# Next image's norm and first fill moved into the preceding pass, step lengths' sums read later, and state sums in batches of four over four column strips

**Profiler page.** How to read it: one execution, slowest core, us unless ns; L and a number is a source line. 1 busy time by engine, 2 the same in 40 slices (tenths; PEclk the granted TensorE clock), 3 DMA queues, 4 the chain that set the end, 5 groups by cost and what they waited for, 6 DMA issues and landing times. The chain is left out here.

```text
span 3318.1 us, 60972 instructions
## 1 busy us (share of the span) xinstructions
PE 2745.2 (83%) x20064; PEld 1384.3 (42%) x20064; DVE 2732.5 (82%) x4350; ACT 1935.1 (58%) x4169; POOL 1813.3 (55%) x1620
## 2 busy tenths in 40 slices
PE   2878888888888888888888888889788888888855
PEld 1444535354352634435253453535345353533510
DVE  1358979888897988889888898988889798888987
ACT  1647475574747657475664747556474755747442
POOL 2116555564655556465555655556565555646576
PEclk8989899998989989899998999989898998989966
DMA  1123141422414142141423315152231414224131
GB/s 37 41 75 95 49 141 55 135 82 75 115 51 135 60 123 95 49 136 50 127 74 101 102 45 150 39 143 74 88 105 48 140 55 138 80 68 118 45 111 55
DMA packets 107438, 290.89 MB, mean 88 GB/s; under 512 B 26605, under 2 KB 28249, under 8 KB 107097
## 3 DMA queue, kind: packets, MB, share of 16 engines
q1 hardware_dynamic: 107096, 286.70, 28.9%
HBM read 181.83 MB, written 39.85 MB: 67 GB/s over the span
## 5 line engine op out<-in xcount | busy, mean ns | idle before, releaser
L782 POOL TENSOR_TENSOR hc<-hst,bcrep 128x512 f32<-128x512 f32 x768 | 1185.7, 1544 | 771.7 <-DVE hst L1292 751.2
L1341 PE MATMUL bank<-hc,sel 128*32 128x512 f32 x1536 | 441.9, 660 | 158.3 <-POOL hc L782 158.3
L1292 DVE TENSOR_TENSOR_SCAN hst<-dec,wr 128x512 f32<-128x512 f32 x320 | 501.9, 1569 | 49.1 <-ACT dec L993 30.4
L1279 DVE TENSOR_TENSOR wr<-durep,bcrep 128x512 f32<-128x512 f32 x768 | 514.0, 669 | 6.0 <-DMA bcrep<-bc_rows 6.0
L993 ACT ACTIVATE bank<-durep,aneg 128x512 f32<-128x512 f32 x304 | 209.1, 689 | 439.8 <-DVE hst L1292 380.0
L877 ACT ACTIVATE ssd<-bank,ncs 128x128 f32<-128x128 f32 x1536 | 439.2, 388 | 15.4 <-PE bank L1341 14.9
L993 ACT ACTIVATE dec<-durep,aneg 128x512 f32<-128x512 f32 x464 | 332.6, 730 | 111.8 <-DVE hst L1292 91.2
L1341 PE MATMUL bank<-xna,wt0a 128*128 128x128 f32 (+2 forms) x1024 | 317.0, 402 | 40.3 <-DVE xnb L1100 32.9
L1292 DVE TENSOR_TENSOR_SCAN hst<-bank,carry,wr 128x512 f32<-128x512 f32 x240 | 307.2, 1280 | 12.2 <-ACT bank L993 0.3
L1341 PE MATMUL bank<-ssd,wcv 64*32 64x512 f32 (+1 forms) x6144 | 311.6, 549 | 0.0
L1158 DVE TENSOR_TENSOR ssd<-ssd,bank 128x1536 f32<-128x1536 f32 x128 | 224.5, 1754 | 97.4 <-PE bank L1341 56.5
(11 more groups left out here) (194 smaller groups left out, 4862.7 us busy)
## 6 DMA issues: line engine op xcount, KB each, us to landing
durep<-scratch SPq DMA_DIRECT2D x192, 512.0 KB, 3.9
bcrep<-bc_rows SPq DMA_DIRECT2D x128, 512.0 KB, 4.5
ssd<-stage SPq DMA_DIRECT2D x384, 140.4 KB, 2.9
ssd<-bcst SPq DMA_DIRECT2D x128, 74.4 KB, 2.5
xa<-in_x_dram SPq DMA_DIRECT2D x16, 512.0 KB, 3.7
scratch<-u SPq DMA_DIRECT2D x32, 256.0 KB, 2.1
scratch<-delta SPq DMA_DIRECT2D x32, 256.0 KB, 2.4
out_dram<-x1a SPq DMA_DIRECT2D x16, 512.0 KB, 4.9
```

Source lines behind the costliest of these rows:

```text
L782: nc.gpsimd.tensor_tensor(hc[:, i % CRING, :], hst[:, i % HRING, :], bcrep[:, g, 1, :], ALU.mult).then_inc(hc_ready.sem, 1)
L1279: nc.vector.tensor_tensor(wr[:, i % WRING, :], durep[:, j % SLOTS_DU, 1, :], bcrep[:, g, 0, :], ALU.mult).then_inc(w_made.sem, 1)
L1292: nc.vector.tensor_tensor_scan(hst[:, i % HRING, :], decay_of(i), wr[:, i % WRING, :], carry[:, g:g + 1] if hf else 0.0, ALU.mult, ALU.add ...
L1341: return nc.tensor.matmul(out, lhsT, rhs, start=start, stop=stop, skip_group_check=True)
```

**Starting point.**

| quantity | before |
|---|---|
| median of 3 runs | 3322.52 us (3319.68 to 3328.58) |
| span of the profiled execution | 3318.1 us |
| PE busy | 2745.2 us (83%) |
| DVE (VectorE) busy | 2732.5 us (82%) |
| ACT (ScalarE) busy | 1935.1 us (58%) |
| POOL (GpSimd) busy | 1813.3 us (55%) |
| mean granted TensorE clock | 0.918 |

**Computes.**

```python
x = x + block0(groupnorm(x))    # Mamba-2 style
x = x + block1(groupnorm(x))    # Mamba-1 style

# block0: zxbcdt = seq @ in_proj_w.T;  xBC = silu(conv3x3_depthwise(xBC) + conv_b)
#   dt = softplus(dt + dt_bias);  dA_cs = cumsum(dt * A) inside each chunk of 128 tokens
#   y  = chunked scan(x, dt, A, B, C) + D * x;  out = (layernorm(y) * z) @ out_proj_w.T

# block1: x_in, delta, B, C = split(seq @ W_proj.T + b_proj);  delta = softplus(delta + dt_bias)
def step(h, inp):               # 192 channels x 16 states, 1024 steps
    d_t, x_t, b_t, c_t = inp
    h = exp(d_t[..., None] * A) * h + (d_t * x_t)[..., None] * b_t[:, None, :]
    return h, einsum('bdn,bn->bd', h, c_t)
#   out = (y + x_in * D) @ W_out.T + b_out
```

**Patch.** The norm of image b+2 and its first fill (tiles 0 and 1) are made in slots 46 and 47 of the pass before the one that used to make them in slot 0; image 0's are made before the first pass. The step lengths' sums are copied by VectorE at the end of slot 7 instead of the start of slot 6, and used on ScalarE in slot 7 and VectorE in slot 9. Sums over states are made in batches of 4 units instead of 2, and the ring `hc` has 8 places instead of 6. The narrow units go to strips 0 and 1 for even groups of states and to 2 and 3 for odd ones, in both halves; `y1b` is copied whole and the last product reads all its 128 rows, so that the two partial sums are added there. `ncs` and `dtu` share the memory of other tensors.

```diff
@@ -60,7 +60,7 @@
 
 SLOTS = UNITS
 FILLS = 8
-FILL_AT = (0, 0, 1, 1, 1, 1, 2, 2)
+FILL_AT = (None, None, 1, 1, 1, 1, 2, 2)
 FILL_COPY_AT = (0, 0, 1, 1, 2, 2, 3, 3)
 
 CONV_ORDER = (0, 3, 1, 2)
@@ -80,6 +80,8 @@
 PRE_AT = SSD_AT + 2 * (NCH - 1) + SSD_LAST
 P1_AT = (4, 5, 6, 7)
 EARLY_AT = 41
+NORM_AT, FILL0_AT = 46, 47
+CSUM_AT = 7
 
 END_AT = (38, 10)
 END_STEPS = 4
@@ -103,11 +105,11 @@
 OUT_AT = 19
 
 
-SLOTS_DU, DRING, WRING, HRING, CRING = 4, 3, 2, 3, 6
+SLOTS_DU, DRING, WRING, HRING, CRING = 4, 3, 2, 3, 8
 LEAD = 3
 
 
-BATCH = 2
+BATCH = 4
 BATCHES = UNITS // BATCH
 HALF_BATCHES = HU // BATCH
 WIDE = NG * WB
@@ -259,14 +261,14 @@
         dtx = sb("dtx", [P, NCH, NH])
         dte = sb("dte", [P, NCH, NH])
         dtl = sb("dtl", [P, NCH, NH])
-        dtu = sb("dtu", [P, NCH, NH])
         dt0 = sb("dt0", [P, NCH, NH])
         da0 = sb("da0", [P, NCH, NH])
         csum = sb("csum", [P, 2, NCH, NH])
         lndt = dtl
-        ncs = sb("ncs", [P, NCH, NH])
+        ncs = dtx
         cexp = sb("cexp", [P, 2, NCH, NH])
         wend = sb("wend", [P, NCH, NH])
+        dtu = wend
         state = sb("state", [P, DI])
         lst = sb("lst", [P, 2, 6])
         lmv = sb("lmv", [P, 2, 2])
@@ -898,7 +900,7 @@
                 for u, at in enumerate(CONV_AT):
                     if s == at + 1:
                         copy_conv(n, u)
-                if s == 6:
+                if s == CSUM_AT:
                     act.wait_ge(csum_ready.sem, csum_ready.at(n, 1))
                     nc.scalar.activation(lndt[:, :, :], lndt[:, :, :], ACT.Ln).then_inc(lndt_ready.sem, 1)
                     nc.scalar.activation(cexp[:, :, :, :], csum[:, :, :, :], ACT.Exp).then_inc(cexp_ready.sem, 1)
@@ -1000,9 +1002,8 @@
 
             def copy_rest(n, hf):
 
-                r = slice(hf * CB_, (hf + 1) * CB_)
                 act.wait_ge(y_sum_ps.sem, y_sum_ps.at(n, HALF_BATCHES * (hf + 1)))
-                nc.scalar.copy(y1b[r, :], bank[B_YSUM][r, :]).then_inc(y1_copied.sem, 1)
+                nc.scalar.copy(y1b[:, :], bank[B_YSUM][:, :]).then_inc(y1_copied.sem, 1)
 
             def finish(n, s, h, par):
 
@@ -1173,23 +1174,12 @@
 
             def first_block_soon(n, s, step, par, last, again):
 
-                if s == 0:
-                    if last:
-
-                        dve.wait_ge(p1_ps.sem, p1_ps.at(n - 1, K_ALL))
-                    normalise_groups(n, 0, xa[:, :], xb[:, :])
                 if s == 5:
                     dve.wait_ge(dtl_ready.sem, dtl_ready.at(n, 1))
                     step(softplus(dtx[:, :, :], dte[:, :, :], dtl[:, :, :], dtu[:, :, :], dt0[:, :, :], step))
                     nc.vector.tensor_tensor(da0[:, :, :], dt0[:, :, :], bc(aneg0[:, :].unsqueeze(1), [P, NCH, NH]),
                                             ALU.mult).then_inc(da_ready.sem, 1)
-                if s == 6:
-                    step(nc.vector.tensor_scalar(lndt[:, :, :], dt0[:, :, :], TINY, None, ALU.max))
-                    dve.wait_ge(cs_ps.sem, cs_ps.at(n, 1))
-                    step(nc.vector.tensor_copy(csum[:, :, :, :].rearrange("p a c h -> p (a c h)"),
-                                               bank[B_CSUM][:, 0:2 * NCH * NH]))
-                    nc.vector.tensor_tensor(wend[:, :, :], csum[:, 1, :, :], csum[:, 0, :, :], ALU.subtract).then_inc(csum_ready.sem, 1)
-                if s == 8:
+                if s == 9:
                     dve.wait_ge(lndt_ready.sem, lndt_ready.at(n, 1))
                     nc.vector.tensor_tensor(ncs[:, :, :], lndt[:, :, :], csum[:, 0, :, :], ALU.subtract).then_inc(ncs_ready.sem, 1)
                     dve.wait_ge(wexp_ready.sem, wexp_ready.at(n, 1))
@@ -1229,6 +1219,12 @@
                     for h in range(2):
                         nc.vector.tensor_scalar(dtt[(1 - h) * CB_:(1 - h) * CB_ + NH, :], bank[FILL_BANKS[(4 + h) % 3]][2 * NS:2 * NS + NH, :],
                                                 dtb[2 * NS:2 * NS + NH, :], None, ALU.add).then_inc(dtt_ready.sem, 1)
+                if s == CSUM_AT:
+                    step(nc.vector.tensor_scalar(lndt[:, :, :], dt0[:, :, :], TINY, None, ALU.max))
+                    dve.wait_ge(cs_ps.sem, cs_ps.at(n, 1))
+                    step(nc.vector.tensor_copy(csum[:, :, :, :].rearrange("p a c h -> p (a c h)"),
+                                               bank[B_CSUM][:, 0:2 * NCH * NH]))
+                    nc.vector.tensor_tensor(wend[:, :, :], csum[:, 1, :, :], csum[:, 0, :, :], ALU.subtract).then_inc(csum_ready.sem, 1)
                 c = chunk_at(s, 2)
                 if c >= 0:
                     attention(n, c)
@@ -1296,6 +1292,7 @@
             loaded_stats(0, early)
             group_deviation(0, 0, early)
             group_variance(0, 0)
+            normalise_groups(0, 0, xa[:, :], xb[:, :])
 
             def run(b, par, scan, end, first, more):
                 step = Steps(dve, dve_steps, b + 1)
@@ -1304,6 +1301,10 @@
                 for s in range(SLOTS if scan or first else END_AT[1] + END_STEPS):
                     if first:
                         first_block_soon(b + 1, s, step, 1 - par, scan, end)
+                    if more and s == NORM_AT:
+
+                        dve.wait_ge(p1_ps.sem, p1_ps.at(b + 1, K_ALL))
+                        normalise_groups(b + 2, 0, xa[:, :], xb[:, :])
                     if s == 0:
                         if end:
                             scan_unit(b - 1, UNITS - 1, False)
@@ -1516,8 +1517,6 @@
             def first_block(n, s, again):
                 for k, at in enumerate(FILL_AT):
                     if s == at:
-                        if k == 0 and again is not None:
-                            pe.wait_ge(p1_copied.sem, p1_copied.at(n - 1, K_ALL))
                         if FILL_TILES[k][1] == 0:
                             fill(n, k)
                 if s == 2:
@@ -1595,7 +1594,7 @@
                 r = slice(hf * CB_, (hf + 1) * CB_)
                 pe.wait_ge(y1_copied.sem, y1_copied.at(n, 2 * hf + 1))
                 pe.wait_ge(p1_copied.sem, p1_copied.at(n, K_MID))
-                mm(bank[B_YSUM][r, :], diag1b[:, r], xcm[:, MID, :], True, False)
+                mm(bank[B_YSUM][0:CB_, :], diag1b[:, r], xcm[:, MID, :], True, False)
 
             def sum_states(n, k, prev):
 
@@ -1608,8 +1607,9 @@
                 pe.wait_ge(hc_ready.sem, hc_ready.at(n, BATCH * (k + 1)))
                 for i in range(BATCH * k, BATCH * (k + 1)):
                     g, blk = unit(i)
-                    r0 = BLK * blk if blk < WB else hf * CB_ + BLK * (blk - WB)
-                    ins = mm(bank[B_YSUM][r0:r0 + BLK, :], sel[:, :], hc[:, i % CRING, :], False, g == NG - 1)
+                    r0 = BLK * blk if blk < WB else g % 2 * CB_ + BLK * (blk - WB)
+                    first, last = (False, g == NG - 1) if blk < WB else (g == 1, g >= NG - 2)
+                    ins = mm(bank[B_YSUM][r0:r0 + BLK, :], sel[:, :], hc[:, i % CRING, :], first, last)
                 ins.then_inc(y_sum_ps.sem, 1)
 
             def finish(n, s, h, par):
@@ -1631,13 +1631,13 @@
                     pe.wait_ge(x1_ps.sem, x1_ps.at(n, 2 * h + m + 1))
                     pe.wait_ge(y1_copied.sem, y1_copied.at(n, 2 * (h + 1)))
                     mm(o, wo1a[:, c], y1a[:, :], False, False)
-                    mm(o, wo1b[r, c], y1b[r, :], False, True).then_inc(o1_ps.sem, 1)
+                    mm(o, wo1b[:, c], y1b[:, :], False, True).then_inc(o1_ps.sem, 1)
 
             def run(b, par, scan, end, first, more):
                 for s in range(SLOTS if scan or first else END_AT[1] + END_STEPS):
-                    if s in (0, BATCH):
+                    if s == 2:
                         if end:
-                            sum_states(b - 1, BATCHES - 2 + s // BATCH, False)
+                            sum_states(b - 1, BATCHES - 1, False)
                     elif scan and s > 2 and (s - 2) % BATCH == 0:
                         sum_states(b, (s - 2) // BATCH - 1, end)
                     for hf in range(2):
@@ -1669,9 +1669,13 @@
                         group_means(b + 2, 0)
                     if more and s == EARLY_AT + 2:
                         group_variances(b + 2, 0)
+                    if more and s == FILL0_AT:
+                        pe.wait_ge(p1_copied.sem, p1_copied.at(b + 1, K_ALL))
+                        fill(b + 2, 0)
 
             group_means(0, 0)
             group_variances(0, 0)
+            fill(0, 0)
             passes(pe, run)
 
 
```

**Predicted.** VectorE's work was taken to bound most of a pass of about 194 us, leaving about 27 us idle to win; 3, 2.5 and 0.5 us sum to 6 us a pass, 90 us over 15 passes: 3235 us, range 3175 to 3295.

**Effect.** Faster: a run takes 1.4% less time than it did.

| quantity | before | after |
|---|---|---|
| median of 4 runs each | 3321.24 us | 3277.74 us |
| ratio of after to before | | 0.9863, 95% interval 0.9848 to 0.9877 |
| span of the profiled execution | 3318.1 us | 3276.6 us (its own time: 3278.29 us) |
| mean granted TensorE clock | 0.918 | 0.894 |

The change saves 43.5 us by the medians, 1.3%; the interval of the ratio gives 41 to 50 us. That is inside the forecast range and on its side, at half of the 86 us that the likeliest case promised.

A forecast was written before the change was run, and what follows sets the result against it.

The forecast's parts named there:

- the likeliest case: Whole kernel: predicted time 3235 us, with a chance of 0.87 of being faster by over 0.3%.
- What bounds the kernel: Most of a pass: VectorE's work bounds it and does not shrink; only its idle time, about 27 us, can be won.
- The step lengths' sums: VectorE's copy: reading almost two slots later hides nearly all of 4.4 us; 2.5 us a pass counted, ScalarE being crowded.
- The relief of TensorE: State sums in four strips: TensorE loses 11 us a pass; VectorE gains 3, a third of some 8 us of waits.
- The early norm and fill: Pass's start: a 2.01 us wait and 3.75 us half-clock fill leave, copies and convolution come sooner; 0.5 us for VectorE.
- The rival, a falling clock: TensorE idles more, clock falls, products take twice as long: 1 us a pass net, 3338 us; slower by over 0.3%: 0.06.

**Why the prediction was half right.**

**What the change did.** It is three parts, and each was run alone against the kernel before. The main cause of the gain is the later read of the step lengths' sums, which alone saved 37 us. The sums over states in four strips saved 17 us, and the early norm with the first fill cost 20 us. With norm and first fill put back into slot 0 the changed kernel ran in 3256 us instead of 3278: by the ratio the other two together save 67 us, 14 more than one by one, of which the early norm and fill take back some 22. The forecast was 6 us a pass, 90 in all: 3 for the strips, 2.5 for the later read, 0.5 for the early norm and fill.

**What bounds the kernel: too coarse, and one premise wrong.** The forecast said that VectorE's idle time, about 27 us of a pass of 194, is all that can be won, and that VectorE's own work does not shrink. TensorE did lose 150 us of busy time for 43.5 us of time. But VectorE's busy time fell by 18.9 us of the 41.5 us by which the profiled span fell, and its idle time by 22.6: some of its instructions had been held up by GpSimd, which counts as busy. And the idle time has three owners. In a window of 31 us among the chunks VectorE was 97% busy before and after. From slot 6 to about slot 13 ScalarE sets the pace, busy for 29.46 of 30.00 us in the changed kernel. At the start of a pass it is the loads of `durep`, the step lengths that decays and scan inputs are made from, and ScalarE's softplus.

**The step lengths' sums: size right, the way to it mostly not.** The forecast counted 2.5 us a pass, more than half of a wait of 4.4 us for TensorE, having taken the rest off for a crowded ScalarE; 37 / 16 = 2.3 us was measured. The wait did go where it was feared to go: with this part alone VectorE waited 6.0 us instead of 71.2 at the copy of the sums, but 55.1 us instead of 9.0 at the subtraction two slots later, for a logarithm of 0.27 us that in the changed kernel stands behind 7 us of table loads, B and C copies and a decay in ScalarE's order. These two waits together gave back 19 us, and VectorE's whole idle time, other waits included, only 6.7 us. The larger part, 26.2 us, is busy time: the scan of unit 8 lost 12.8 us in 16 passes and the subtraction itself another 12.8, because they no longer start while GpSimd multiplies. The forecast had no term for that, so that 2.3 lies so near 2.5 is in good part luck. Putting the subtraction another two slots later in the changed kernel changed the time by no more than the uncertainty, and VectorE's waits for decays grew from 18.6 to 92.4 us.

**The relief of TensorE: direction right, size wrong.** The forecast had the batch of four cost 1.05 us, and it costs 1.06; it expected 0.9 us less TensorE work in each of 12 batches of a pass, and TensorE lost 173 us with this part alone, 11 us a pass. The term that was mis-sized is the share handed to VectorE: 3 us a pass were counted, 1.1 were measured (17 / 16). The waits that this share was to come from, VectorE's for TensorE in the chunks, did not shrink: at the attention product they were 56.5 us before and 55.0 with this part alone, and where D times x is added to a chunk's output they rose from 47.5 to 62.0 us. TensorE's own for VectorE's carried state rose from 43.8 to 68.2. So they were hardly a queue behind the sums over states; that they are the chunk's own chain through three engines fits, and no run isolates it. What was won came in the projections' slots, where VectorE's waits for ScalarE's softplus fell from 48.9 to 23.2 us.

**The early norm and fill: wrong sign.** The forecast took the 2.01 us wait and the fill of 3.75 us off the pass's start and counted a gain of 0.5 us a pass; a loss of 1.3 us was measured (20 to 22 us in all). The step that failed is to leave VectorE's own work out of it because "it does not shrink": where it stands also matters. In slot 0 the norm ran while a load was on its way that VectorE's last scans trigger and that takes about 4 us; a filler instruction put back there in 15 passes cost 7 to 10 us for 24 us of work. In slot 46 little else holds VectorE up, and the same filler there cost 34 us (23 to 48) for 24.5 us of work. As for the fill, TensorE waits for its bank to be copied out (5.9 us before, 59.8 after), behind a decay that waits for that load and behind the softplus. What that wait costs in time was not measured: no run has the fill early without the norm, or the norm without the fill.

**The rival, a falling clock.** The granted clock fell from 0.918 to 0.894, as the strongest case against the forecast had it, and the kernel was faster all the same. With the four strips alone the clock was 0.895; there the sums' own matmuls lost 202.7 us of busy time and TensorE as a whole 172.9, so the rest of its work got 29.8 us longer. In the changed kernel these are 214.2, 149.9 and 64.3 us, and with norm and fill put back into slot 0 TensorE is busy 25 us less, so much of the difference goes with the early fill. How much of it reached the end of a pass was not measured by itself; it is part of the 17 us net.

**What stays open.** The two gains measured alone give the product 0.9950 x 0.9889 = 0.9840, and the two together gave 0.9798, 14 us more, with an uncertainty of about 13. Most of it stands at one wait, VectorE's for ScalarE's softplus: it is 48.9 us before, 59.0 with the later read alone, 23.2 with the strips alone and 23.6 with both, so that the strips take 26 us from it alone and 35 in company. Why the later read lengthens it was not found. The split of the later read's gain into held-up instructions and idle time is read from two traces; no run lifts the one without the other. Nor is it known what the early fill would be worth without the early norm's cost.

**What to carry to other kernels.**

Where all engines walk through the same slots, price a piece of work by its place: a filler of the same length in the old and the new slot gives both prices in two runs, and here they were about a third of its length (7 to 10 us for 24) and at least about all of it (34, 23 to 48, for 24.5). Work beside a load that is already on its way was cheap here, and moving it off "the critical start" exposed the load. A busy engine is not one whose work is fixed: look for instructions of one form with two lengths, and for what runs beside the long ones. Before a wait is moved, look up who makes the next value in the chain and what stands before it in that engine's order; the wait goes there.

**What the runs showed of the hardware.**

A VectorE (DVE) scan with both inputs in SBUF stalls when a GpSimd (POOL) multiplication is running at its start, and one whose decay is read from a PSUM bank does not. Two scans of the changed kernel, and GpSimd beside them:

```profile
1810.91 2.03 DVE L1288 TENSOR_TENSOR_SCAN hst<-dec,wr 128x512 f32<-128x512 f32 x1 [0.18 <-issue]
...
1815.43 1.23 DVE L1288 TENSOR_TENSOR_SCAN hst<-dec,wr 128x512 f32<-128x512 f32 x1
```

```profile
1810.23 1.63 POOL L784 TENSOR_TENSOR hc<-hst,bcrep 128x512 f32<-128x512 f32 x1
...
1814.60 0.18 POOL L787 COPY carry<-hst 128x1 f32<-128x1 f32 x1
1816.73 1.64 POOL L784 TENSOR_TENSOR hc<-hst,bcrep 128x512 f32<-128x512 f32 x1 [1.96 <-DVE hst L1288]
1818.31 0.18 POOL L787 COPY carry<-hst 128x1 f32<-128x1 f32 x1
1823.37 1.56 POOL L784 TENSOR_TENSOR hc<-hst,bcrep 128x512 f32<-128x512 f32 x1 [4.88 <-DVE hst L1288]
```

The scan at 1810.91 started 0.95 us before the multiplication's end (1811.86) and took 2.03 us; that at 1815.43 found GpSimd idle and took 1.23. Over the whole trace of the kernel before, of the scans without a carry, 155 from an SBUF decay that started 0.3 us or more before a multiplication's end had a median of 2.04 us, and 152 with no multiplication in flight 1.21 us; 16 from a bank with a multiplication in flight took 1.22 us. With a carry, 123 scans from a bank took 1.28 us with one in flight. Each of the 155 lasted as long as the multiplication still ran, plus 1.08 to 1.09 us, so the scan went on only when GpSimd was done. The Trainium skill ("SBUF — State Buffer", "SBUF: two separate sides") describes an exclusive lock between the two engines, which a VectorE instruction with two SBUF inputs and a GpSimd instruction that reads SBUF can't hold at the same time; the trace agrees, 0.8 us a hit where 0.95 us of the multiplication were left.

This is also where the later read's gain was larger than its waits. In the kernel before the subtraction behind the logarithm came while GpSimd multiplied, and took 1.00 us here and 1.06 on average, where 0.26 is its length alone:

```profile
1839.57 1.00 DVE L1194 TENSOR_TENSOR ncs<-dtl,csum 128x96 f32<-128x96 f32 x1 [0.26 <-ACT dtl L903]
```

```profile
1838.89 1.56 POOL L782 TENSOR_TENSOR hc<-hst,bcrep 128x512 f32<-128x512 f32 x1 [0.18 <-DVE hst L1292]
```

With the sums read later alone it always took 0.26 us, and the scan of unit 8 fell from 2.08 to 1.28 us on average, 12.8 us in 16 passes each. In the changed kernel that scan starts at 1821.99, right behind the wait for the logarithm, with GpSimd idle since 1818.49.
